# A staging tile of its own for each of the first 16 splits, constants first, row biases late

**Trace summary.** How to read it: one execution, slowest core, us unless ns; L and a number is a source line. 1 busy time by engine, 2 the same in 40 slices (tenths; PEclk the granted TensorE clock), 3 DMA queues, 4 the chain that set the end, 5 groups by cost and what they waited for, 6 DMA issues and landing times.

```text
span 2588.9 us, 37432 instructions; the slowest of 8 cores (2561.3 to 2588.9 us)
## 1 busy us (share of the span) xinstructions
PE 2416.9 (93%) x13800; PEld 958.3 (37%) x13800; DVE 1243.0 (48%) x1197; ACT 1041.6 (40%) x1294; POOL 117.7 (5%) x108
## 2 busy tenths in 40 slices
PE   4799999999998999999999999879999889999996
PEld 1344433433332333344333333323333334434442
DVE  3324365465555555343454455556566444343343
ACT  3334354454545555433444445444444222212211
POOL 0000000000000000000000000001111011010111
PEclk9899999999999999999999999989999989999998
DMA  7765563263334231332521522153231132110111
GB/s 203 206 199 166 159 224 124 66 220 127 120 97 176 83 114 42 100 125 94 208 102 41 187 81 82 54 188 106 90 108 56 37 123 97 42 65 29 38 66 49
DMA packets 163280, 290.91 MB, mean 112 GB/s; under 512 B 9888, under 2 KB 105248, under 8 KB 160032
## 3 DMA queue, kind: packets, MB, share of 16 engines
q1 hardware_dynamic: 163104, 288.52, 34.0%
HBM read 196.21 MB, written 92.27 MB: 111 GB/s over the span
## 4 chain that ended last, share of the span: by engine, by line
PE 82%; DMA 8%; issue 3%; DVE 3%; ACT 2%; POOL 1%; SPq 1%; ACTq 0%; DVEq 0%; POOLq 0%
PE O L904 19%; PE S L878 13%; PE F L756 9%; PE F L757 8%; PE F L758 8%; PE O L756 5%; PE O L758 5%; PE O L757 5%; PE S L756 3%; PE S L758 3%; PE S L757 3%; DMA stg<-x_fullT 2%; DMA arA<-x_scr 2%; DMA stg<-qkv_wT 2%; DMA vs_scr<-arA 1%
## 5 line engine op out<-in xcount | busy, mean ns | idle before, releaser
L1106 ACT ACTIVATE arB<-S,mneg 128x1024 f32<-128x1024 f32 (+6 forms) x640 | 585.5, 963 | 649.3 <-PE S L878 354.9
L904 PE MATMUL O<-arB 128*64 128x512 f32 (+7 forms) x2560 | 528.9, 534 | 15.5 <-ACT t L990 15.5
L1226 DVE TENSOR_TENSOR wsum<-wsum,arB 128x2048 f32<-128x2048 f32 x168 | 385.5, 2295 | 280.4 <-ACT arB L1106 279.9
L756 PE MATMUL F<-arA 128*128 128x512 bf16 x1080 | 416.9, 386 | 61.9 <-DVE arA L1133 24.3
L878 PE MATMUL S<-arB 64*128 64x512 bf16 (+7 forms) x3840 | 407.7, 343 | 19.4 <-ACT arB L1106 13.4
L757 PE MATMUL F<-arA 128*128 128x512 bf16 x1080 | 414.6, 384 | 0.0
L758 PE MATMUL F<-arA 128*128 128x512 bf16 x1080 | 414.3, 384 | 0.0
L878 PEld LDWEIGHTS S<-arB 64*128 64x128 bf16 x3840 | 149.1, 94 | 351.6 <-issue 248.5
L1226 DVE TENSOR_TENSOR tot<-tot,arB 128x512 f32<-128x512 f32 (+7 forms) x248 | 184.1, 742 | 177.0 <-ACT arB L1106 162.6
L904 PEld LDWEIGHTS O<-arB 128*64 128x64 f32 x2560 | 154.2, 136 | 289.7 <-issue 284.9
L1020 ACT ACTIVATE wsum<-S,b 128x512 f32<-128x512 f32 x128 | 87.9, 687 | 337.6 <-PE S L758 329.8
(11 more groups left out here) (111 smaller groups left out, 1949.2 us busy)
## 6 DMA issues: line engine op xcount, KB each, us to landing
arB<-ks_scr SPq DMA_DIRECT2D x80, 512.0 KB, 4.4
arB<-vs_scr SPq DMA_DIRECT2D x80, 512.0 KB, 5.7
xs_scr<-arA SPq DMA_DIRECT2D x12, 2048.0 KB, 12.6
arA<-xs_scr SPq DMA_DIRECT2D x12, 2048.0 KB, 9.3
stg<-x_fullT SPq DMA_DIRECT2D x32, 512.0 KB, 5.5
ks_scr<-arA SPq DMA_DIRECT2D x64, 256.0 KB, 2.9
vs_scr<-arA SPq DMA_DIRECT2D x64, 256.0 KB, 3.0
stg<-qkv_wT SPq DMA_DIRECT2D x24, 512.0 KB, 5.6
```

The lines of the kernel that those rows point to most:

```text
L756: e.matmul(out, lh, rh, start=start, stop=False)
L904: last = e.matmul(self.O[0][64 * h:64 * h + 64, q0:512], vt[:, 64 * h:64 * h + 64], p[:, h, q0:512], start=(cc == 0), stop=(cc == 8 * g + 7))
L1106: e.activation(out=self.p32[G % 2][:, par, :, q0:512], in_=self.S[par][:, :, q0:512], func=AF.Exp, bias=self.mneg[:, u:u + 1], scale=0.125 ...
L1226: e.tensor_tensor(out, a, b, ALU.add).then_inc(self.s["v_sum"], 1)
```

**Old kernel.**

| | before |
|---|---|
| time, median of 3 runs | 2593.22 us (2591.28 to 2630.62) |
| time of the profiled execution | 2590.52 us |
| span of its slowest core (core 2) | 2588.9 us |
| spans of the 8 cores | 2561.3 to 2588.9 us |
| busy: TensorE, VectorE, ScalarE, GpSimd | 2416.9, 1243.0, 1041.6, 117.7 us |
| DMA | 290.91 MB, mean 112 GB/s |
| chain that ended last | PE 82%, DMA 8%, issue 3%, DVE 3%, ACT 2% |
| 40 slices of 64.7 us, TensorE busy in tenths | 4799999999998999999999999879999889999996 |
| TensorE clock granted, in tenths, same slices | 9899999999999999999999999999989999989998 |

**Task.**

```python
def _L0_attn_ref(data, qkv_w, qkv_b, out_w, out_b):
    qkv = jnp.einsum('btc,oc->bto', data, qkv_w) + qkv_b
    q, k, v = jnp.split(qkv, 3, axis=2)
    ...
    att = jnp.einsum('bhqd,bhkd->bhqk', q, k) * scale
    att = jnp.where(causal[None, None, :, :], att, -jnp.inf)
    att = jax.nn.softmax(att, axis=-1)
    out = jnp.einsum('bhqk,bhkd->bhqd', att, v)
    out = out.transpose(0, 2, 1, 3).reshape(B, T, C)
    return jnp.einsum('btc,oc->bto', out, out_w) + out_b

def _L0_ffn_ref(x, U1, V1, b1, U2, V2, b2):
    P = jnp.einsum('bsd,dr->bsr', x, U1)
    H = jax.nn.gelu(jnp.einsum('bsr,rf->bsf', P, V1) + b1)
    Q = jnp.einsum('bsf,fr->bsr', H, U2)
    return jnp.einsum('bsr,rd->bsd', Q, V2) + b2

x = L0_attn_data
x = _layernorm(x + _L0_attn_ref(x, ...), axis=-1)
x = _layernorm(x + _L0_ffn_ref(x, ...), axis=-1)
```

**Patch.** The first 16 splits have a staging tile of their own each (EARLY = 16), cut from arB; splits 16 and later turn through the three staging tiles as before. SyncE issues the constants (qkvb, ident, mask, b1) first, then 19 loads without a wait. The load of the row biases (rowb) moves from the start to the first output tile. The first loads and exponentials of attention, which write to arB, wait for VectorE's 16th split. The numbers of the splits are now given as they are put into the list; their order is the same.

```diff
+EARLY = 16
...
+        self.first_stg = [cut(Bb, 4 * i, 4).bitcast(F32) for i in range(EARLY)]
...
+    def stage(self, n):
+
+        return self.first_stg[n] if n < EARLY else self.stg[n % STG]
...
-        e.dma_start(out=self.qkvb, in_=self.d_qkvb).then_inc(s["c_const"], 16)
-        for n in range(STG):
+        for t, d in ((self.qkvb, self.d_qkvb), (self.ident, self.d_ident), (self.mask, self.d_mask),
+                     (self.b1, self.d_b1)):
+            e.dma_start(out=t, in_=d).then_inc(s["c_const"], 16)
+        for n in range(EARLY + STG):
             self.sp_stage(e, n)
-        for t, d in ((self.ident, self.d_ident), (self.mask, self.d_mask), (self.b1, self.d_b1)):
-            e.dma_start(out=t, in_=d).then_inc(s["c_const"], 16)
-        e.dma_start(out=self.rowb, in_=self.d_ob[0, :].partition_broadcast(128)).then_inc(s["c_bias"], 16)
         for it in w.items:
             kind, k = it[0], it[1]
-            if kind == "lt" and k + STG < len(w.ls):
+            if kind == "lt" and EARLY <= k < len(w.ls) - STG:
                 e.wait_ge(s["v_ls"], k + 1)
                 self.sp_stage(e, k + STG)
...
+                if k == 0:
+                    e.wait_ge(s["v_ls"], EARLY)
...
             elif kind == "al2":
                 if k == 0:
                     self.sp_stored(e, 160)
+                    e.dma_start(out=self.rowb,
+                                in_=self.d_ob[0, :].partition_broadcast(128)).then_inc(s["c_bias"], 16)
...
     def sp_stage(self, e, n):
         src, st, hi, lo = self.split_io(n)
-        e.dma_start(out=st, in_=src).then_inc(self.s["c_stg"][n % STG], 16)
+        if n < EARLY:
+            e.dma_start(out=st, in_=src).then_inc(self.s["c_early"][n], 16)
+        else:
+            e.dma_start(out=st, in_=src).then_inc(self.s["c_stg"][n % STG], 16)
...
     def act_split(self, e, n):
...
-        e.wait_ge(s["c_stg"][n % STG], 16 * (n // STG + 1))
+        if n < EARLY:
+            e.wait_ge(s["c_early"][n], 16)
+        else:
+            e.wait_ge(s["c_stg"][n % STG], 16 * ((n - EARLY) // STG + 1))
...
     def act_exp(self, e, G):
...
+        if G == 0:
+            e.wait_ge(s["v_ls"], EARLY)
```

More of the change, by code:

```diff
@@ L27, in __init__ @@
         self.tick = 0
-        self.ls_put = 0
         self.banks = 0
@@ L69, in put @@
     def put(self, *item):
-        if item[0] == "ha":
-            assert item[1] == self.ls_put, (item, self.ls[item[1]], self.ls_put)
-            self.ls_put += 1
         self.items.append(item)
@@ L114, in run @@
         k = item[0]
+        if k == "ha":
+            n = len(self.ls)
+            self.ls_no[item[1]] = n
+            self.ls.append(item[1])
+            self.put("ha", n)
+            self.after(1, "lt", n)
+            return
         if k == "n2":
@@ L131, in run @@
             self.after(1, "n6", *item[1:])
-        elif k == "ha":
-            self.after(1, "lt", *item[1:])
         elif k == "lt":
-            tag = self.ls[item[1]][0]
+            tag = self.ls[item[1]]
             if tag[0] == "x" and tag[2] == 3:
@@ L146, in open, with do_split @@
         self.banks += 1
[L149 to L157, removed]
+    def do_split(self, *tag):
+        self.run(("ha", tag))
     def piece(self, key, k, n=PIECES, then="ev", lag=2):
@@ L208, in next_chunk @@
         for k in range(4):
-            self.after(2 + 3 * k, "ha", self.ls_no[("x", n, k)])
+            self.after(2 + 3 * k, "ha", ("x", n, k))
     def weights(self, kind, lag):
         for i in range(4):
-            self.after(lag + 3 * i, "ha", self.ls_no[(kind, 1, i)])
+            self.after(lag + 3 * i, "ha", (kind, 1, i))
     def both(self, f1, f2):
@@ L244, in tile_out @@
                     for w in (2 * k, 2 * k + 1):
-                        out.append(lambda w=w: self.do_split(self.ls_no[("wo", w)]))
+                        out.append(lambda w=w: self.do_split("wo", w))
                 out.append(self.piece(key, k, then="res", lag=1))
@@ L251, in tile_out @@
             for w in range(2):
-                out.append(lambda w=w: self.do_split(self.ls_no[("u1", w)]))
+                out.append(lambda w=w: self.do_split("u1", w))
         if ti > 0:
@@ L350, in build @@
         order += [("v", 0, i) for i in range(4)]
-        order += [("x", c, k) for c in range(2, 12) for k in range(4)]
-        order += [(w, 1, i) for w in "qkv" for i in range(4)]
-        order += [("wo", i) for i in range(8)] + [("u1", i) for i in range(2)]
         ws = [(w, k) for k in range(8) for w in ("v1", "u2")] + [("v2", 0), ("v2", 1)]
-        order += ws
-        self.ls = [(t, None) for t in order]
-        self.ls_no = {t: n for n, t in enumerate(order)}
         pro = self.project(0, 0)
         for n in range(5):
[L360 to L363, removed]
+            self.do_split(*order[n])
+            self.step()
+        rest = order[5:]
         for n, f in enumerate(pro):
-            if rest and n >= 0:
-                self.do_split(self.ls_no[rest.pop(0)])
+            if rest:
+                self.do_split(*rest.pop(0))
             f()
@@ L389, in build @@
             if n % 2 == 0:
-                self.do_split(self.ls_no[ws.pop(0)])
+                self.do_split(*ws.pop(0))
             f()
@@ L531, in __init__ @@
             self.sem(name)
-        for name, n in (("c_stg", STG), ("c_xs", 2), ("c_xl", 2), ("c_st", OST), ("c_kv", KV_SLOTS),
+        for name, n in (("c_early", EARLY), ("c_stg", STG), ("c_xs", 2), ("c_xl", 2), ("c_st", OST), ("c_kv", KV_SLOTS),
                         ("c_q", Q_SLOTS), ("c_at", 2), ("c_att", 2), ("c_x1", 2), ("c_x1r", 2), ("c_y", 2)):
@@ L600, in fbank @@
         return self.F[(self.bno[key] - 1) % NF]
+    def stage(self, n):
+        return self.first_stg[n] if n < EARLY else self.stg[n % STG]
     def split_io(self, n):
-        tag = self.w.ls[n][0]
-        st = self.stg[n % STG]
+        tag = self.w.ls[n]
+        st = self.stage(n)
         kind = tag[0]
@@ L744, in sp_kv @@
         R, g, p = w.units[u]
+        if n == 0:
+            e.wait_ge(s["v_ls"], EARLY)
         if n >= KV_SLOTS:
@@ L1033, in act_split @@
         w, s = self.w, self.s
-        tag = w.ls[n][0]
+        tag = w.ls[n]
         src, st, hi, lo = self.split_io(n)
-        e.wait_ge(s["c_stg"][n % STG], 16 * (n // STG + 1))
+        if n < EARLY:
+            e.wait_ge(s["c_early"][n], 16)
+        else:
+            e.wait_ge(s["c_stg"][n % STG], 16 * ((n - EARLY) // STG + 1))
         if tag[0] == "x" and tag[2] == 0 and tag[1] >= 2:
```

**Estimate beforehand.** It took the kernel to be bound by its inputs, not TensorE, where the change acts: 35 us lost + 3 from earlier splits - 17 of TensorE standing = 21 us gained, giving 2571 us, range 2554 to 2592.

**Outcome.** Run time stayed within half a per cent, down by 0.36%.

The changed kernel takes 2584.98 us (median of 7 runs) against 2591.91 us of the kernel before; the ratio is 0.9964, with a 95% interval of 0.9952 to 0.9975. That is 9.3 us, between 6.5 and 12.4 us, where 21 us were forecast.

The account below looks back on a forecast made before the run.

Parts of the forecast that it names:

- the kernel was bound by its inputs there: From 20 to 80 us, where the change acts, inputs and not TensorE were said to limit the kernel; 35 us lost.
- the loop over three staging tiles: Chain from 20 to 80 us: split a tile, free it, load the next; forecast to go for splits up to 18.
- 19 loads and a 2 MB store would take until about 62 us: Queue: 10.0 MB of loads end near 49 us at 230 GB/s, chunk 0's store and two q stores follow; about 62 us.
- TensorE would stand until 64: First projection: TensorE was to stand from 47 to about 64 us, 17 us, for load 19's split and the eviction behind it.
- three free banks would let TensorE do six tiles first: First projection: with three banks TensorE works through six tiles of 24 matmuls, 5 us each, from about 17 us.
- 35 us were lost between 20 and 80 us: TensorE ran 171 matmuls fewer than 60 us hold, at 0.206 us each: 35 us lost.
- all but 17 would come back: Sum of the early stretch: 35 + 3 - 17 = 21 us gained, the 17 being TensorE's wait from 47 to about 64 us.
- the 0.206 us itself: Time per TensorE matmul at full clock without waits, from 97 matmuls in 20 us; used to size the lost time.
- constants in front would add 3 us: At the start, ScalarE's first wait, on b1's transfer at 12.5 us, goes; splits start about 3 us earlier.
- the lead would reach the end: Later work, in TensorE's order and almost without gaps, should keep the 21 us; denser transfers may give little back.

Follow-up runs that it names:

- A kernel that was 26.1 us ahead near the end of the first projection: Changed kernel with 17 tiles of their own (EARLY = 17) and chunk 2's four splits 12 items later in the list; ratio 0.9864.

**Why the prediction was wrong in its size.**

The measured outcome, 9.3 us (6.5 to 12.4) where 21 were forecast, has one main cause. The first load behind the burst, load 19 counted from 0, landed about 15 us earlier on the slowest cores (62.4 us instead of 77.2), and no earlier than that, because it lay in SyncE's queue behind two stores of 2 MB. In both kernels TensorE stops behind five tiles, at the first bounds matmul (the four matmuls with ones that sum the squares of q), until load 19 has landed, been split, and let ScalarE evict the fourth q tile. That matmul starts at 77.5 us before and at 65.0 us after, as a mean of the cores, and from there to GpSimd's first operation on bst, near the end of the first projection, both take about as long (67.5 and 66.9 us). With the two 2 MB stores moved behind load 19 the bounds matmul starts at 51.7 us, so the place in the queue sets it.

- **That the kernel was bound by its inputs there, and by the loop over three staging tiles: right.** With the staging tiles alone the ratio was 0.9957; with constants and row biases alone it was 0.9999.
- **That 19 loads and a 2 MB store would take until about 62 us, and TensorE would stand until 64: right in time, partly by luck.** Split 19 began at 62.50 us and TensorE went on at 64.86 us. But ahead of load 19 lay two stores of 2 MB and two of 256 KB, where the estimate had one and two. The 19 loads before it were in by 45 us, not 49 (split 18 began at 44.98 us), and the transfers ran at 300 GB/s from 40 to 60 us, where the estimate used 230; the errors cancelled. The Trainium skill, in "DMA: Bandwidth & Descriptors", section "Queues, rings and completion order", states that each DMA engine consumes the descriptors of one ring in order. The trace agrees: 19.25 us from issue to landing behind the two 2 MB stores, at most 6.2 us without them.
- **That three free banks would let TensorE do six tiles first: wrong, and this is the step that failed.** The bounds behind the fifth tile need the squares of the fourth q tile, which ScalarE makes after split 19. They also take one of the three banks, so the sixth tile needs the fourth q tile's bank, which the same eviction frees. TensorE stopped at 44.1 us after five tiles, not at 47 after six, and stood 20.7 us, not 17. By the forecast's own figures (tiles of 5 us from 17 us) five tiles end at 42 us and the wait until 64 is 22 us, so the gain is 16 us and not 21: this step alone put in one tile of 5 us too much. The same comes out when the one instruction is followed: the bounds started at 79.59 us on the slowest core before, and could be expected at 64, 15.6 us earlier.
- **That 35 us were lost between 20 and 80 us and that all but 17 would come back: the 17 is too small.** 171 matmuls were missing there before; 116 are missing now (175 run where 291 fit), which at 0.206 us is 24 us. Of these, 20.7 us are the wait, 1.0 us the bounds matmul with the gap behind it, and 1.4 us the first six matmuls of the sixth tile, which took 0.59, then 0.43 to 0.37 us instead of 0.22: the granted clock, 1.00 before TensorE stood, was 0.53 in these 2.7 us and 1.00 again in the 4 us behind them. Here 0.43 us goes with the 1.2 GHz level and 0.22 with that of 2.4 GHz. (TensorE's first eleven matmuls, from 15.6 to 20.2 us, also start 0.43 us apart, though the granted clock reads 1.00 there; why stays open.) The rest is in the 0.206 us itself. The stretch that it was read from holds a bounds group of four short matmuls (0.40 us together); the projection's own matmuls start 0.216 us apart at full clock.
- **That constants in front would add 3 us: right for the first split, wrong as a term of the sum.** ScalarE's first split went from 13.96 to 10.74 us and TensorE's first matmul from 17.62 to 15.61 us on the slowest cores. The sum added this start, and yet let the tiles begin at about 17 us, where they began before; when they begin earlier, TensorE only stands longer until load 19. With the loop over three tiles still in place, the reordering bought nothing that could be seen. Beside the burst, constants and row biases together moved the bounds by about 2.5 us (68.2 us with them where they were, 65.7 with them moved).
- **The core that was read.** The slowest core of the profile before reached the bounds 2.1 us later than the mean of the eight (79.59 against 77.5 us), so that its pair with the slowest core of the profile after, 14.7 us, flatters the change; the mean gains 12.5 us.
- **That the lead would reach the end: right as far as the runs can tell.** A kernel that was 26.1 us ahead near the end of the first projection had a mean span 28.4 us shorter. The change is 13.1 us ahead there in one profile and 11.8 in another. Its mean span was 11.5 us shorter over seven runs on one chip; in the first measurement the mean over five runs is 2565.3 us, 10.9 us under that of the one profile of before (2576.2 us). The time is that of the slowest core, and its gain of 9.3 us (6.5 to 12.4) lies a little under. From core to core the rest of the kernel differs by more than this: in the two first profiles core 6 is 12.1 us ahead near the end of the first projection and 17.5 us behind at the end of its span, while core 2 goes from 16.4 to 39.3 us ahead. Whether a part of the missing 2 to 4 us has a cause in the change is left open.

What remains after the change is a row of waits on one queue. With load 19 in the burst, or with the stores behind it, the bounds started at 51 to 52 us, but TensorE stopped again one tile later, for loads of chunk 2 behind the same stores (and, with the stores moved, for the store of chunk 0 itself), and the projection ended about when it had before (GpSimd's first operation on bst at 133.5 and 132.2 us, against 131.9 and 133.3 in two profiles of the change). With load 19 in the burst and the splits of chunk 2 moved behind the evictions that they held up, the projection did end earlier, that operation coming at 118.9 us, with a ratio of 0.9864 (0.9794 to 0.9934). No run moved the splits of chunk 2 alone.

**What to carry to other kernels.**

When loads are put ahead of everything, find in the order of each engine the first instruction that TensorE cannot pass, count every user of a bank on the way (the bounds too), follow it back through the evictions and splits that stand ahead of it to one transfer, and forecast when that transfer lands with all stores that are queued before it. Compare the start of that same instruction before and after; lost matmuls in a stretch and savings at its front are not terms that can be added to it. When such a wait is taken away, look for the next one behind the same stores before promising its length.

**What the runs showed of the hardware.**

SyncE does not issue 19 loads at once. An issue that takes 0.4 to 0.5 us at the start took up to 5.94 us in the burst, and the first load went out at 2.92 us, the last before 38.6 us; the store of chunk 0, whose data had been split by about 20 us, was issued at 38.71 us.

```profile
33.70 4.90 SPq L717 DMA_DIRECT2D stg<-qkv_wT  x3
38.71 1.48 SPq L644 DMA_DIRECT2D xs_scr<-arA  x1
40.28 0.38 SPq L734 DMA_DIRECT2D qs_scr<-arA  x1
40.76 1.15 SPq L644 DMA_DIRECT2D xs_scr<-arA  x1
41.99 1.08 SPq L734 DMA_DIRECT2D qs_scr<-arA  x1
43.16 0.98 SPq L717 DMA_DIRECT2D stg<-qkv_wT  x1
```

So this burst also delayed what else SyncE had to issue, and the two stores, which the loop had issued about 27 us apart (27.18 and 54.36 us in the kernel before), went out 2 us apart, right ahead of the load that mattered.
